# A two-part edit of the layer-norm steps: where epsilon is added, and in what order the last stage normalises

## The chip, the cores and the metric

The kernel runs on all 8 cores of one Trainium2 chip. Each core runs the same program on its own two sequences; the cores exchange nothing. The metric is the device time in microseconds of the slowest of the eight cores, taken as the median of several executions. Of the kernel before there are three: 194.42 us in the median, 193.73 the lowest, 196.31 the highest.

In the text PE is TensorE, DVE is VectorE, ACT is ScalarE, POOL is GpSimd and SP is the engine whose queue issues the DMAs.

## What is computed

The input is `x`, 16 sequences of 512 tokens by 256 channels. Cut to what matters:

```python
def _layernorm(x, axis=-1, eps=1e-05):
    m = jnp.mean(x, axis=axis, keepdims=True)
    v = jnp.var(x, axis=axis, keepdims=True)
    return (x - m) / jnp.sqrt(v + eps)

# attention-like part: a linear recurrence along the sequence
u = einsum('bld,nd->bln', layernorm(x), B)
h[t] = A * h[t-1] + u[t]                      # associative_scan
x = x + layernorm(einsum('bln,on->blo', h, W) + b)
# feed-forward part, with ternary weights w and a scale s for each output
h = silu(tlin(layernorm(x), w1, s1)) * tlin(layernorm(x), w2, s2)     # 256 -> 1024
h = gelu(tlin(h, h1, hs1))                                            # 1024 -> 1024
h = gelu(tlin(h, h2, hs2))                                            # 1024 -> 1024
x = x + layernorm(tlin(h, w3, s3))                                    # 1024 -> 256
```

So each token passes through four layer norms. The kernel numbers them as kinds: 0 on the input, 1 on the output of the recurrence, 2 on the input of the feed-forward part, 3 on its output.

## The kernel before

Each core has two sequences, called tiles t0 and t1. A tile is 512 tokens, held as 4 blocks of 128 tokens (tokens on the partitions, 256 channels along the row). For the matrix products a block is transposed on PE; every f32 operand of the feed-forward part is split into two f16 halves, `hi` and `lo`, so each product is two matmuls (lines 377 and 378).

Every engine has its own list of instructions, written out by hand in the order in which they run, with semaphores between the engines. Nothing is scheduled by a tool: the order in the source is the order on the engine. PE runs, in order: the transposes, the recurrence's input and output products of t0 (`turn`, `drive`, `readout`), the transposes of kind 2 and the `up` products of t0, the `mix` products of t0 with the recurrence of t1 between them, `up` of t1 with the last product (`down_part`) of t0 between, `mix` of t1, and `down_part` of t1. DVE follows with the work on the results, ACT does the activations and casts the weights from f32 to f16 (line 578), POOL works out the layer norm's scale factor.

A layer norm of one block is spread over two engines:

- `statistics` on DVE: `bn_stats` over the row (line 697), then `bn_aggr`, which leaves mean and variance in `mean_var` (line 699).
- `rstd_of` on POOL: `var_plus = variance + eps` (line 338), then `rstd = var_plus ** -0.5` (line 341), each 128x1.
- On DVE again: `normalise` (line 703) computes `(src - mean) * rstd` in one instruction, for kinds 0 and 2 and, in the last stage, for kind 3. Kind 1 needs no subtraction at this place: `mid_stage` (line 754) scales and adds in one instruction and takes the mean off later.

DVE's list is arranged so that another block's work stands between the statistics and the use of the factor where there is such work. At the end of the program there is little: `z_stage` (line 824) scales the block of the last product into `proj` and takes the statistics, `out_stage` normalises (line 703) and adds `x_mid` (line 833), and SP stores the block. For t1 the order is z0, z1, out0, z2, out1, z3, out2, out3, with a small read of the range check between z1 and out0 (line 929).

At the start, `y_stage` (statistics of kind 1), `mid_stage` (the addition and the statistics of kind 2) and `ln2` (line 703) of the blocks of t0 alternate with the two halves of the recurrence (`scan`, line 735). PE needs the blocks of `ln2` for the transposes of line 385, and stands in its list before the transposes of blocks 2 and 3 with all later `up` products behind them. The statistics of kind 0 of t1 are put into the `up` steps of t0 (steps 13 and 14), and the others of t1 into the `mix` steps of t0.

## Time and profile before

| What | us |
|---|---|
| median of 3 executions | 194.42 |
| lowest, highest | 193.73, 196.31 |
| the profiled execution: span of its slowest core (core 4) | 194.9 |
| spans of the other cores | 190.3 to 193.4 |
| PE busy | 184.2 |
| DVE busy | 128.7 |
| ACT busy | 77.8 |
| POOL busy | 29.8 |

The time of a kernel is that of its slowest core, so the profiled execution's own time is its span of 194.9 us, 0.5 us above the median of the three. Engines: busy time counts an instruction from its start to its end, and instructions of one engine overlap a little, so two starts can be closer together than the duration of the first. The views used below are the page's head lines, the list of cores, the timeline of an engine (start, duration, line, operation, output and inputs, and in brackets how long the engine idled before it and who released it), the summary of a tile, and the busy time by stretches.

### The profile page before, as it was taken

How to read it: one execution, taken by the hardware profiler on the slowest of the kernel's cores; microseconds unless marked ns; L12 is line 12 of the kernel's file. 1: busy time of each engine (PE TensorE's matmuls, PEld its weight loads, DVE VectorE, ACT ScalarE, POOL GpSimd, SP SyncE). 2: the span in 40 equal slices, each digit the busy share in tenths (PEclk: the TensorE clock that was granted, in tenths of full speed). 3: DMA queues.
4: the chain of work that ended last, by engine and by line, in shares of the span. 5: the costliest groups of instructions: out<-in, count | busy, mean ns of one | idle time of the engine just before them, and what ended most of it. 6: DMA issues, size and time to landing. Idle time of an engine off the chain costs nothing.

```text
span 194.9 us, 2651 instructions; the slowest of 8 cores (190.3 to 194.9 us)
## 1 busy us (share of the span) xinstructions
PE 184.2 (95%) x966; PEld 105.7 (54%) x966; DVE 128.7 (66%) x326; ACT 77.8 (40%) x126; POOL 29.8 (15%) x79
## 2 busy tenths in 40 slices
PE   7699999999999999999999999999999999999940
PEld 7368687655455674454444666644444444444830
DVE  1533889998299766965997455746889733242781
ACT  3108367875998251141465444822122121232200
POOL 3512352006000014610000000003220000000160
PEclk9856999999999999999999999999999999999997
DMA  5799999997000000000000000000100000000011
GB/s 131 194 313 262 252 336 328 318 346 274 5 0 3 0 0 0 2 0 3 0 0 0 0 3 0 0 0 0 57 27 27 2 0 3 0 0 0 0 59 61
DMA packets 4627, 14.65 MB, mean 75 GB/s; under 512 B 769, under 2 KB 2818, under 8 KB 3202
## 3 DMA queue, kind: packets, MB, share of 16 engines
q1 hardware_dynamic: 4610, 14.44, 23.7%
q8 instruction: 9, 0.15, 0.3%
q14 instruction: 8, 0.07, 0.1%
HBM read 13.39 MB, written 1.05 MB: 74 GB/s over the span
## 4 chain that ended last, share of the span: by engine, by line
PE 87%; DVE 5%; DMA 2%; POOL 2%; issue 1%; POOLq 0%; SPq 0%
PE ffn L377 31%; PE ffn L378 31%; PE ffn L405 2%; DMA x_io<-x_dram 2%; PE attn L377 2%; PE attn L393 2%; PE attn L385 2%; PE attn L476 2%; PE attn L477 2%; DVE stats L697 2%; PE down L476 2%; PE down L477 2%; PE down L378 2%; PE down L377 2%; PE attn L378 2%; PE down L393 2%
## 5 line engine op out<-in xcount | busy, mean ns | idle before, releaser
L377 PE MATMUL ffn<-h_op,w_f 128*128 128x512 f16 x224 | 84.9, 379 | 0.0
L378 PE MATMUL ffn<-h_op,w_f 128*128 128x512 f16 x224 | 84.9, 379 | 0.0
L632 ACT ACTIVATE full<-ffn,mix_scale 128x512 f32<-128x512 f32 x28 | 19.3, 688 | 70.6 <-PE ffn L378 70.6
L807 DVE TENSOR_SCALAR h_op<-full 128x512 f16<-128x512 f32 x32 | 13.6, 425 | 35.7 <-ACT full L632 35.5
L378 PEld LDWEIGHTS ffn<-h_op,w_f 128*128 128x128 f16 x224 | 21.9, 98 | 26.1
L377 PEld LDWEIGHTS ffn<-h_op,w_f 128*128 128x128 f16 x224 | 21.9, 98 | 25.9
L714 DVE SCALAR_TENSOR_TENSOR h_op<-full,h_op 128x512 f16<-128x512 f32 (+1 forms) x56 | 34.3, 612 | 1.3
L338 POOL TENSOR_TENSOR var_plus<-mean_var,eps 128x1 f32<-128x1 f32 x32 | 7.4, 231 | 156.9 <-DVE mean_var L699 156.6
L378 PE MATMUL ffn<-x_op,w_f 128*128 128x256 f16 (+1 forms) x96 | 26.4, 308 | 0.0
L377 PE MATMUL ffn<-x_op,w_f 128*128 128x256 f16 (+1 forms) x96 | 26.4, 308 | 0.0
L341 POOL TENSOR_TENSOR rstd<-var_plus,minus_half 128x1 f32<-128x1 f32 x32 | 19.8, 617 | 2.5
L779 DVE SCALAR_TENSOR_TENSOR full<-ffn,gate_scale,full 128x256 f32<-128x256 f32 (+1 forms) x24 | 13.6, 567 | 8.9 <-ACT full L608 8.8
L608 ACT ACTIVATE full<-ffn,silu_scale 128x256 f32<-128x256 f32 (+1 forms) x24 | 12.9, 539 | 13.3 <-PE ffn L378 13.3
L616 ACT ACTIVATE h_op<-full 128x256 f16<-128x256 f32 (+1 forms) x24 | 11.6, 483 | 3.2 <-DVE full L779 3.1
L378 PEld LDWEIGHTS ffn<-x_op,w_f 128*128 128x128 f16 x96 | 9.4, 98 | 4.7
L377 PEld LDWEIGHTS ffn<-x_op,w_f 128*128 128x128 f16 x96 | 9.4, 98 | 4.6
L692 DVE SCALAR_TENSOR_TENSOR w_f<-w_f 128x2048 f32<-128x2048 f32 x5 | 11.4, 2288 | 0.0
L578 ACT ACTIVATE w_f<-w_f 128x1024 f16<-128x1024 f32 x10 | 10.1, 1056 | 0.0
L692 DVE SCALAR_TENSOR_TENSOR h_op<-h_op,w_f 128x2048 f32<-128x2048 f32 x4 | 9.2, 2289 | 0.0
L578 ACT ACTIVATE w_f<-h_op 128x1024 f16<-128x1024 f32 x8 | 8.0, 1046 | 0.0
L385 PE MATMUL attn<-ident,normed 128*128 128x128 f32 x32 | 5.7, 301 | 2.1 <-DVE normed L703 1.9
L476 PE MATMUL attn<-w_f,h_op 128*128 128x256 f16 x32 | 7.2, 273 | 0.0
(90 smaller groups left out, 203.2 us busy)
## 6 DMA issues: line engine op xcount, KB each, us to landing
w_f<-w_dram SPq DMA_DIRECT2D x5, 1024.0 KB, 25.1
h_op<-w_dram SPq DMA_DIRECT2D x4, 1024.0 KB, 12.4
w_spare<-w_dram SPq DMA_DIRECT2D x2, 1024.0 KB, 23.4
x_io<-x_dram SPq DMA_DIRECT2D x8, 128.0 KB, 13.8
out_dram<-x_io SPq DMA_DIRECT2D x8, 128.0 KB, 2.0
bw_sb<-bw_dram SPq DMA_DIRECT2D x2, 256.0 KB, 4.9
rows_sb<-rows_dram SPq DMA_DIRECT2D x1, 256.0 KB, 15.9
b_row<-rows_dram SPq DMA_DIRECT2D x1, 1.0 KB
```

The costliest lines, as they stand in the source:

```text
L341: pool.tensor_tensor(rstd[:, kind, j:j + 1], var_plus[:, kind, j:j + 1], minus_half[:, :], ALU.pow).then_inc(rstd_done[kind], 1)
L377: pe.matmul(bank, w, hi(op)[:, k, cols], start=start, stop=False)
L378: return pe.matmul(bank, w, lo(op)[:, k, cols], start=False, stop=stop)
L476: pe.matmul(bank, hi(h_op[2])[:, k, j * P:(j + 1) * P], w, start=(k == 0), stop=False)
L578: act.activation(w_f16[:, n * CC:(n + 1) * CC], staged(piece)[:, at:at + CC], ACT.Copy) \
L608: act.activation(full[i % UNIT_BUFS][:, cols], up_banks(t, i)[0], ACT.Silu, scale=silu_scale[:, c:c + 1]).then_inc(silu_done, 1)
L616: act.activation(hi(h_op[0])[:, c, seq], full[i % UNIT_BUFS][:, cols], ACT.Copy).then_inc(h0_hi, 1)
L632: act.activation(full[n % UNIT_BUFS][:, :], mix_bank(t, n)[:, :], ACT.Gelu, scale=mix_scale[:, layer, c:c + 1]).then_inc(gelu_done, 1)
L692: dve.scalar_tensor_tensor(out=staged(n), in0=staged(n), scalar=0.0, in1=w_f16[:, n * WC:(n + 1) * WC], op0=ALU.add, op1=ALU.not_equal, ac ...
L714: dve.scalar_tensor_tensor(out=lo(op)[part], in0=src, scalar=2.0 ** power, in1=hi(op)[part], op0=ALU.mult, op1=ALU.subtract, accum_out=tot ...
L779: dve.scalar_tensor_tensor(out=full[i % UNIT_BUFS][:, cols], in0=up_banks(t, i)[1], scalar=gate_scale[:, c:c + 1], in1=full[i % UNIT_BUFS] ...
L807: dve.tensor_scalar(hi(op)[part], full[n % UNIT_BUFS][:, :], 2.0 ** power, None, ALU.mult).then_inc(g_hi, 1)
```

## The change

Two things are edited, for all four kinds and for the last kind alone.

- `eps` is added on DVE. `statistics` gets a third instruction, a `tensor_scalar` of 128x1 that waits for the aggregate and writes `var_plus`; POOL's own addition is dropped, and it waits for DVE's. The constant tile `eps` is no longer needed; a tile of ones takes its place as the input of the instruction that loads ACT's tables.
- The last stage splits the subtraction from the scaling. `z_stage` takes the mean off `proj` right behind the statistics, with no wait for POOL; `out_stage` waits for `rstd` and does `proj * rstd + x_mid` in one instruction, in place of `normalise` and the addition.

```diff
@@ gpsimd: rstd_of
-                pool.wait_ge(var_done[kind], no)
-                pool.tensor_tensor(var_plus[:, kind, j:j + 1], mean_var[:, kind, j, 1:2],
-                                   eps[:, :], ALU.add).then_inc(var_eps[kind], 1)
                 pool.wait_ge(var_eps[kind], no)
                 pool.tensor_tensor(rstd[:, kind, j:j + 1], var_plus[:, kind, j:j + 1],
                                    minus_half[:, :], ALU.pow).then_inc(rstd_done[kind], 1)
@@ vector: statistics
                 dve.bn_aggr(mean_var[:, kind, j, :], stats[:, kind, j, :]).then_inc(var_done[kind], 1)
+                dve.wait_ge(var_done[kind], block_no(t, j))
+                dve.tensor_scalar(var_plus[:, kind, j:j + 1], mean_var[:, kind, j, 1:2], EPS, None,
+                                  ALU.add).then_inc(var_eps[kind], 1)
@@ vector: z_stage
                     statistics(3, t, j, proj[:, j, :])
+                    dve.tensor_scalar(proj[:, j, :], proj[:, j, :], mean_var[:, 3, j, 0:1], None,
+                                      ALU.subtract).then_inc(z_centred, 1)
@@ vector: out_stage
-                    normalise(3, t, j, proj, proj).then_inc(z_normed, 1)
-                    dve.wait_ge(z_normed, no)
+                    dve.wait_ge(z_centred, no)
                     dve.wait_ge(mid_settled, no)
-                    dve.tensor_tensor(x_io[t.par][:, j, :], x_mid[t.par][:, j, :], proj[:, j, :],
-                                      ALU.add).then_inc(out_ready, 1)
+                    dve.wait_ge(rstd_done[3], no)
+                    dve.scalar_tensor_tensor(out=x_io[t.par][:, j, :], in0=proj[:, j, :],
+                                             scalar=rstd[:, 3, j:j + 1], in1=x_mid[t.par][:, j, :],
+                                             op0=ALU.mult, op1=ALU.add).then_inc(out_ready, 1)
```

The change adds 32 small instructions to DVE (4 kinds, 8 blocks) and takes 32 from POOL; the last stage keeps its number of large instructions on DVE. How that lies in DVE's list in the head of the program, from the second block's `y_stage` to the first `ln2` of t0 (`ffn` is the bank with the output of the recurrence), is seen here. Before:

```order
L697 BN_STATS stats<-ffn 128x6 [waits readout_done]
L699 BN_AGGR mean_var<-stats 128x2 [waits stats_done1]
L754 SCALAR_TENSOR_TENSOR x_mid<-ffn,rstd,x_io 128x256 [waits rstd_done1]
L697 BN_STATS stats<-x_mid 128x6 [waits mid_ready]
L699 BN_AGGR mean_var<-stats 128x2 [waits stats_done2]
L754 SCALAR_TENSOR_TENSOR x_mid<-ffn,rstd,x_io 128x256 [waits rstd_done1]
L697 BN_STATS stats<-x_mid 128x6 [waits mid_ready]
L699 BN_AGGR mean_var<-stats 128x2 [waits stats_done2]
L703 TENSOR_SCALAR normed<-x_mid,mean_var,rstd 128x256 [waits rstd_done2]
```

And in the changed kernel, the same stretch of DVE's list:

```order
L694 BN_STATS stats<-ffn 128x6 [waits readout_done]
L696 BN_AGGR mean_var<-stats 128x2 [waits stats_done1]
L698 TENSOR_SCALAR var_plus<-mean_var 128x1 [waits var_done1]
L754 SCALAR_TENSOR_TENSOR x_mid<-ffn,rstd,x_io 128x256 [waits rstd_done1]
L694 BN_STATS stats<-x_mid 128x6 [waits mid_ready]
L696 BN_AGGR mean_var<-stats 128x2 [waits stats_done2]
L698 TENSOR_SCALAR var_plus<-mean_var 128x1 [waits var_done2]
L754 SCALAR_TENSOR_TENSOR x_mid<-ffn,rstd,x_io 128x256 [waits rstd_done1]
L694 BN_STATS stats<-x_mid 128x6 [waits mid_ready]
L696 BN_AGGR mean_var<-stats 128x2 [waits stats_done2]
L698 TENSOR_SCALAR var_plus<-mean_var 128x1 [waits var_done2]
L703 TENSOR_SCALAR normed<-x_mid,mean_var,rstd 128x256 [waits rstd_done2]
```

Behind every aggregate now stands an instruction that waits for it, so what followed the aggregate at once before now stands behind that wait.

The end of the program on DVE, from the last `z_stage` (`attn` is the bank with the last product) to the last output block. Before:

```order
L824 TENSOR_TENSOR proj<-attn,s_row 128x256 [waits s3_made,down_done]
L697 BN_STATS stats<-proj 128x6 [waits z_ready]
L699 BN_AGGR mean_var<-stats 128x2 [waits stats_done3]
L703 TENSOR_SCALAR proj<-proj,mean_var,rstd 128x256 [waits rstd_done3]
L833 TENSOR_TENSOR x_io<-x_mid,proj 128x256 [waits mid_settled,z_normed]
L703 TENSOR_SCALAR proj<-proj,mean_var,rstd 128x256 [waits rstd_done3]
L833 TENSOR_TENSOR x_io<-x_mid,proj 128x256 [waits mid_settled,z_normed]
```

And changed:

```order
L824 TENSOR_TENSOR proj<-attn,s_row 128x256 [waits s3_made,down_done]
L694 BN_STATS stats<-proj 128x6 [waits z_ready]
L696 BN_AGGR mean_var<-stats 128x2 [waits stats_done3]
L698 TENSOR_SCALAR var_plus<-mean_var 128x1 [waits var_done3]
L827 TENSOR_SCALAR proj<-proj,mean_var 128x256
L835 SCALAR_TENSOR_TENSOR x_io<-proj,rstd,x_mid 128x256 [waits rstd_done3,mid_settled,z_centred] x2
```

Between the last aggregate and the last output there were four large instructions, two of block 2 and two of block 3; now there is a small one and three large ones, and only one large one of block 3 stands behind the wait for POOL.

## Rows read from the trace of the kernel before

**Rows 1.** The page's head: span, and busy time of the engines.

```profile
span 194.9 us, 2651 instructions; the slowest of 8 cores (190.3 to 194.9 us)
...
PE 184.2 (95%) x966; PEld 105.7 (54%) x966; DVE 128.7 (66%) x326; ACT 77.8 (40%) x126; POOL 29.8 (15%) x79
```

**Rows 2.** List of cores: span, mean granted TensorE clock.

```profile
core 0: 191.1 us, clock 0.988
...
core 4: 194.9 us, clock 0.967
```

**Rows 3.** Timeline, core 4, 5 to 7 us, second input block: start, duration, instruction.

```profile
5.67 0.18 DVE L699 BATCH_NORM_AGGREGATE mean_var<-stats 128x2 f32<-128x6 f32 x1
...
5.93 0.27 POOL L338 TENSOR_TENSOR var_plus<-mean_var,eps 128x1 f32<-128x1 f32 x1 [1.61 <-DVE mean_var L699]
6.28 0.55 POOL L341 TENSOR_TENSOR rstd<-var_plus,minus_half 128x1 f32<-128x1 f32 x1
6.30 0.41 PE L385 MATMUL attn<-ident,normed 128*128 128x128 f32 x2 [1.12 <-DVE normed L703]
...
6.87 0.41 DVE L703 TENSOR_SCALAR normed<-x_io,mean_var,rstd 128x256 f32<-128x256 f32 x1 [0.71 <-POOL rstd L341]
```

**Rows 4.** Timeline of DVE, core 4, two small neighbours at 32.8 us.

```profile
32.75 0.15 DVE L761 SCALAR_TENSOR_TENSOR y_shift<-mean_var,rstd 128x4 f32<-128x4 f32 x1
32.82 0.47 DVE L779 SCALAR_TENSOR_TENSOR full<-ffn,gate_scale,full 128x256 f32<-128x256 f32 x1
```

**Rows 5.** Timeline, core 4, 18 to 31 us, DVE, POOL and PE.

```profile
18.59 0.18 DVE L699 BATCH_NORM_AGGREGATE mean_var<-stats 128x2 f32<-128x6 f32 x1
18.69 0.45 DVE L754 SCALAR_TENSOR_TENSOR x_mid<-ffn,rstd,x_io 128x256 f32<-128x256 f32 x1
...
22.20 0.74 DVE L735 TENSOR_TENSOR_SCAN state<-a_sb,state,down 128x256 f32<-128x256 f32 x1
...
25.75 0.48 DVE L754 SCALAR_TENSOR_TENSOR x_mid<-ffn,rstd,x_io 128x256 f32<-128x256 f32 x1
...
28.73 0.76 POOL L341 TENSOR_TENSOR rstd<-var_plus,minus_half 128x1 f32<-128x1 f32 x1
...
29.01 1.00 DVE L703 TENSOR_SCALAR normed<-x_mid,mean_var,rstd 128x256 f32<-128x256 f32 x2
...
30.07 0.44 PE L385 MATMUL attn<-ident,normed 128*128 128x128 f32 x2 [0.16 <-DVE normed L703]
```

**Rows 6.** Timeline, core 4, 48 to 51 us, DVE, ACT and PE.

```profile
48.29 0.41 DVE L703 TENSOR_SCALAR normed<-x_io,mean_var,rstd 128x256 f32<-128x256 f32 x1 [0.51 <-POOL rstd L341]
48.62 0.48 DVE L779 SCALAR_TENSOR_TENSOR full<-ffn,gate_scale,full 128x256 f32<-128x256 f32 x1
...
49.45 1.99 ACT L578 ACTIVATE w_f<-w_spare 128x1024 f16<-128x1024 f32 x2
...
50.64 0.38 PE L377 MATMUL attn<-h_op,w_f 128*128 128x512 f16 x1
```

**Rows 7.** Timeline, core 4, the last stage of t1, DVE and POOL.

```profile
183.76 0.18 DVE L699 BATCH_NORM_AGGREGATE mean_var<-stats 128x2 f32<-128x6 f32 x1
183.93 0.42 DVE L824 TENSOR_TENSOR proj<-down,s_row 128x256 f32<-128x256 f32 x1
...
187.68 0.42 DVE L824 TENSOR_TENSOR proj<-attn,s_row 128x256 f32<-128x256 f32 x1
...
188.59 0.18 DVE L699 BATCH_NORM_AGGREGATE mean_var<-stats 128x2 f32<-128x6 f32 x1
...
189.20 0.74 POOL L341 TENSOR_TENSOR rstd<-var_plus,minus_half 128x1 f32<-128x1 f32 x1
...
189.98 0.41 DVE L703 TENSOR_SCALAR proj<-proj,mean_var,rstd 128x256 f32<-128x256 f32 x1 [0.44 <-POOL rstd L341]
190.42 0.43 DVE L833 TENSOR_TENSOR x_io<-x_mid,proj 128x256 f32<-128x256 f32 x1
```

**Rows 8.** Busy time by stretches, core 4: engines, granted clock, DMA share, GB/s.

```profile
8.00:17.00 9.00, 9.00 (x22) 6.00 (x22) 3.08 (x8) 2.70 (x4) 2.42 (x8) 0.50 1.00 319
```

More of the change, by code:

```diff
@@ L89, in ssm_ffn_kernel @@
         ones = sb("ones", [P, 1])
-        eps = sb("eps", [P, 1])
+        one = sb("one", [P, 1])
         minus_half = sb("minus_half", [P, 1])
@@ L170, in ssm_ffn_kernel @@
         z_ready = sem("z_ready")
-        z_normed = sem("z_normed")
+        z_centred = sem("z_centred")
         out_ready = sem("out_ready")
@@ L318, in _ @@
             pool.memset(ident[:, :], 0.0).then_inc(pool_step, 1)
-            pool.memset(eps[:, :], EPS).then_inc(pool_step, 1)
+            pool.memset(one[:, :], 1.0).then_inc(pool_step, 1)
             pool.memset(minus_half[:, :], -0.5).then_inc(pool_step, 1)
@@ L581, in load_table @@
             def load_table(func):
-                act.activation(table_seed[:, :], eps[:, :], func)
+                act.activation(table_seed[:, :], one[:, :], func)
             def one_pass(exact):
```

## The prediction, as it was made before the changed kernel was run

> **What bounds the kernel now.** I read the page's head first: PE is busy 184.2 of 194.9 us [rows 1]. From 31 us to the last product the timeline of PE has no gap to speak of, so between those points DVE, ACT and POOL cost nothing unless they hold PE up. What is left for a change of the layer norms is the head (before 31 us), the few places in the middle where PE has no margin, and the tail behind PE's last product. The list of cores comes next: core 4 sets the time, with 194.9 us, while core 0 needs 191.1 [rows 2]. The stretches show why: from 8 to 17 us core 4's PE was granted 0.50 of its clock, that is 1.2 and not 2.4 GHz [rows 8], after it had idled 1.12 us ahead of its first transposes [rows 3], and once more ahead of the second pair, for the second input block; on core 0 the clock stayed up. So core 4's timeline is the one to work on. Its chain of waits runs through DMA, DVE, POOL and PE in turn until PE's transposes at 30.07 us [rows 5], then along PE, then through DVE and POOL of the last block [rows 7].
>
> **Unit costs.** Before, the instruction behind an aggregate started 0.10 us after the aggregate's start (18.59 to 18.69) [rows 5]. Now the small addition stands there and waits for the aggregate to end: 0.18, and 0.03 for an instruction that waits for the one in front of it on DVE (190.39 to 190.42) [rows 7], so it starts at 0.21. No 128x1 addition is in DVE's trace; the nearest row is the 128x4 one, which takes 0.15 us and lets the next start after 0.07 [rows 4]. I take both. So every `statistics` holds DVE 0.21 + 0.07 - 0.10 = **0.18 us** longer. Bounds: the next instruction could start 0.04 behind the small one, as one does behind the 1x1 instruction of line 929, for 0.15 in all; or only at its end, 0.21 + 0.15 - 0.10 = 0.26. On the other side POOL's power starts earlier. Before: aggregate's end 5.85, power's start 6.28, 0.43 us [rows 3]; other additions on POOL are 0.08 shorter than the 0.27 of this row, which makes 0.35. Now: 0.03 + 0.15 + 0.08 (5.85 to 5.93, the way from DVE to POOL [rows 3]) = 0.26. So the way to the factor is **0.17 us shorter** (0.09 where it was 0.35). The step is a trade: DVE pays 0.18 each time, and 0.09 to 0.17 comes back only where the factor is waited for.
>
> **Head, step by step, on core 4.**
> - Second input block: DVE waits 0.71 us for the factor, and PE for DVE [rows 3]. Gain 0.17, and PE, then bound by its own work, hands it on to 18.1 us: -0.17.
> - From the second `y_stage` three statistics lie one behind the other on DVE before the first `ln2` (the pieces in the order fence): 3 x 0.18 = +0.54. The second `ln2` had been waiting about 0.05 for POOL and now does not, so the scan at 22.20, for which PE waits [rows 5], comes at -0.17 + 0.54 - 0.05 = +0.32.
> - Blocks 2 and 3: PE's readouts follow the scan, +0.32. The addition of block 2 at 25.75 [rows 5] had waited 0.16 for POOL; two statistics stand ahead of it, but the second starts when PE is done, so only one counts: +0.18 - 0.16 = +0.02. The two `mid_stage` behind it add 2 x 0.18 = +0.36, which puts the pair of `ln2` at 29.01 [rows 5] at +0.70. The second of the pair had waited for the power that ended at 29.49 and started at 29.53, 0.52 behind the first; now it follows 0.33 behind it (as two such neighbours do without a wait), so -0.19. The transposes at 30.07 [rows 5] come at **+0.51**. Everything on PE is behind them.
>
> **Middle.** At `up` steps 13 and 14 four statistics of t1 stand in a row: +0.72 on DVE. The fourth normalisation had idled 0.51 for POOL [rows 6] and need not any longer: +0.21 for the instruction at 48.62. ACT waits for it before it casts the next weights at 49.45, and PE's step at 50.64 [rows 6] starts right behind the first of the two casts (half of 1.99, so 50.45), with a gap of 0.14 in PE's row. So this **+0.21** reaches PE. The statistics in the mixes of both tiles stand where DVE waits for ACT between two `gelu` results and PE runs four banks ahead; they cost nothing, and would cost 0.18 each if that wait were gone. The 32 additions taken from POOL are worth nothing beyond the waits counted; POOL is busy 29.8 us in all [rows 1].
>
> **Tail.** Nothing changes in PE's end. DVE: the centring of block 0 (0.33, start to start) and its small addition (0.18) now stand ahead of z1, which had waited 0.07: z1 at 183.93 comes at +0.44 [rows 7]. A later round on DVE is now 0.46 + 0.46 (product, statistics: half of 187.68 to 188.59 each, rounded) + 0.28 (aggregate and small addition) + 0.33 (centring, start to start as 48.29 to 48.62 [rows 6]) + 0.40 (the joint instruction, 0.48 long [rows 6] less the same 0.08 of overlap) = 1.93. Two rounds and 0.04 for the range check lie between z1 and z3: 3.90, where 3.75 lay before (183.93 to 187.68 [rows 7]): +0.15. So z3, at 187.68 [rows 7], comes at +0.59. From z3 to the end: before 3.17 us (187.68 to 190.85) [rows 7]. Now 0.92 to the aggregate, 0.21 to the small addition, 0.15 + 0.08 to the power, 0.74 for it, 0.04, and 0.48 for the joint instruction (as a same-sized one at 48.62 [rows 6]): 2.62. Gain 0.55. The tail as a whole: **+0.04**. The saving is real at the last block and is paid back ahead of it, because DVE and not POOL is what the four blocks queue for. With 0.55 for the power, as it has without company on DVE [rows 3], the tail would be -0.15; its upper end is rival 3.
>
> The power took 0.74 in place of 0.55 where a DVE instruction with two SBUF inputs had just begun (189.11, power at 189.20 [rows 7]). The Trainium skill, page "SBUF — State Buffer", section "Who interferes with whom", says more: a DVE instruction with two SBUF inputs, or a `tensor_scalar` in a two-port mode, and a GpSimd instruction shut each other out, the second waiting for the whole of the first. The trace agrees that they disturb each other, but with 0.19 us where 0.34 of the DVE instruction was left.
>
> **Sum.** -0.17 + 0.49 + 0.19 (head: +0.51), + 0.21, + 0.04 = +0.76 us. Against the profiled execution: 194.9 + 0.8 = 195.7. That execution lies 0.5 above the median of the three runs, so the median comes to 194.42 + 0.76 = **195.2 us**, +0.4%. Six statistics of the head, four of the middle and four of the tail lie on the path; with the cheap bound (0.03 less each) it is 0.4 less, with the dear one (0.08 more each) 1.1 more. Own range of this case, with the tail's bound: 194.6 to 196.3.
>
> **Rivals.**
> 1. *The start gets faster and DVE has slack after all.* PE idles less for the second block, and the delays I add on DVE could fall into waits that I took for full. For it: core 0, whose second block came early, has DVE waiting for POOL before each of its four input blocks' normalisations, and later for ACT, so it gains twice and loses little. If the head gives 0.0, the middle 0.0 and the tail -0.5: 193.9. Chance 0.2.
> 2. *The clock stays up.* Core 4's PE fell to 1.2 GHz after the gap of 1.12 us [rows 3] and a second one behind it, which shrinks by 0.17. If that were enough, core 4 would do as core 0, up to 3.8 us less [rows 2], while cores 3 and 5 stay at about 193.4: 193.0, with all of them 191. Against it: the gaps come from the DMA, and the first of them, the longer one, is as long as before. Chance 0.08, of it 0.02 for a gain over 2%.
> 3. *The shared port.* If the power in the tail is shut out by the centring and by the joint instruction of block 2 (two SBUF inputs), it starts to count at that one's end: 187.68 + 0.59 + 0.92 + 0.28 + 0.33 + 0.48 = 190.28, + 0.55 + 0.04 + 0.48 = 191.35 in place of 190.85: tail +0.5. Sum +1.2: 195.6. This is the time that the skill's rule in "SBUF — State Buffer" would give. Chance 0.15.
> 4. *A second fall of the clock*, which ends slower. PE's waits at 22 to 30 us grow, the one at 30.07 from 0.16 (and the one ahead of its first pair) by 0.5. If the granted clock fell there, PE, which is full from then on, would do nine microseconds' work as slowly as in [rows 8]: at half clock 9.0 us hold 4.5 us of work, so +4.5. 194.42 + 0.8 + 4.5 = 199.7. It decides from gaps like the one of 1.12 [rows 3] with its follower; mine reach about 0.7 in one piece. Chance 0.05.
> 5. *The change does not do what it says.* The centring could still stand behind the wait; the order shows no wait there, so I give it 0.02, at 195.7.
>
> **Numbers.** The forecast has 0.5. The executions shown spread from 193.7 to 196.3, and that spread stands beside every case. The range that holds 8 in 10 runs from 193.4 (rival 1 and the better part of 2) to 196.5 (forecast with the dear bound, rival 3). Two per cent is 3.9 us, about what a measurement of this kernel can tell from no change: faster by more needs 190.5, only all of rival 2, 0.02; slower by more needs 198.3, only rival 4, 0.05; within 0.93.
>
> **What would show it.** In the new timeline: the small addition at about 0.15 us, starting 0.21 behind the aggregate's start, and the next instruction 0.07 behind it; the power 0.26 behind the aggregate's end; on a core with a late second block the transposes of blocks 2 and 3 later by 0.5 relative to the input's arrival; the step at 50.64 another 0.2 later; from the last z product to the last output 2.6 us and not 3.17, but from the first z product to the last 5.4 and not 4.84. I am wrong if the small addition lets the next one start at once (then the head gains), if it blocks DVE longer than 0.26, or if another core, with its clock up or down, sets the time.

## The result, and the profile after

The changed kernel takes 196.38 us in the median of 20 executions, the kernel before 194.35 us on the same chip. The ratio is **1.006, 95% interval 1.003 to 1.009**. It leaves out the executions that lay over 1.5% above the fastest or had the cores of one die at a lower clock, which is why it is less than the quotient of the medians. That is +1.2 us, where I had forecast +0.76. By the 2% bound it is no change; by its interval it is a loss.

The page of the changed kernel and its list of cores:

```profile
span 196.0 us, 2651 instructions; the slowest of 8 cores (191.3 to 196.0 us)
...
PE 184.2 (94%) x966; PEld 105.6 (54%) x966; DVE 133.1 (68%) x358; ACT 78.0 (40%) x126; POOL 21.6 (11%) x47
```

```profile
core 0: 193.0 us, clock 0.986
...
core 3: 191.3 us, clock 0.986
core 4: 196.0 us, clock 0.964
```

Against [rows 1], PE has the same 184.2 us; DVE has 32 instructions and 4.4 us more, POOL 32 fewer and 8.2 us less. Core 4 is the late one here too, as in [rows 2]. This profiled execution took 197.91 us, 1.9 more than its slowest span, and so it is in the timed executions (1.85 to 1.90 us in the mean for the kernels that have the second pass). The text ahead of the prediction took span and time for the same thing.

Timeline of core 4, second input block (start, duration, instruction; in brackets the idle time ahead and its releaser):

```profile
5.47 0.18 DVE L696 BATCH_NORM_AGGREGATE mean_var<-stats 128x2 f32<-128x6 f32 x1
5.69 0.15 DVE L698 TENSOR_SCALAR var_plus<-mean_var 128x1 f32<-128x1 f32 x1
5.76 0.40 DVE L703 TENSOR_SCALAR normed<-x_io,mean_var,rstd 128x256 f32<-128x256 f32 x1
6.61 0.41 DVE L703 TENSOR_SCALAR normed<-x_io,mean_var,rstd 128x256 f32<-128x256 f32 x1 [0.45 <-POOL rstd L338]
...
5.92 0.65 POOL L338 TENSOR_TENSOR rstd<-var_plus,minus_half 128x1 f32<-128x1 f32 x1 [1.57 <-DVE var_plus L698]
```

The unit costs came as forecast: the small addition takes 0.15 us, starts 0.22 behind the aggregate's start, and the next instruction follows 0.07 later. The power starts 0.27 behind the aggregate's end (5.65 to 5.92), where it was 0.43 [rows 3]. But it takes 0.65 and not 0.55, with the normalisation of line 703 beside it (5.76 to 6.16), where before it began after that one had ended. So only 0.06 of the 0.17 us reaches the second normalisation (5.47 to 6.61 is 1.14, against 5.67 to 6.87 = 1.20 in [rows 3]).

Core 4 at the end of the head, DVE, POOL and PE:

```profile
29.62 0.50 DVE L703 TENSOR_SCALAR normed<-x_mid,mean_var,rstd 128x256 f32<-128x256 f32 x1
...
30.04 0.55 DVE L703 TENSOR_SCALAR normed<-x_mid,mean_var,rstd 128x256 f32<-128x256 f32 x1
...
29.05 0.55 POOL L338 TENSOR_TENSOR rstd<-var_plus,minus_half 128x1 f32<-128x1 f32 x1 [1.15 <-DVE var_plus L698]
29.57 0.86 POOL L352 TENSOR_SCALAR s_row<-rows_sb 128x256 f32<-128x256 f32 x1
...
30.17 0.91 PE L382 MATMUL attn<-ident,normed 128*128 128x128 f32 x4 [0.67 <-DVE normed L703]
...
30.64 0.33 PE L382 MATMUL attn<-ident,normed 128*128 128x128 f32 x1
...
30.91 0.27 PE L374 MATMUL ffn<-x_op,w_f 128*128 128x256 f16 x1
```

These answer to the last rows of [rows 5]. POOL's power is done at 29.60, before DVE gets to the pair of normalisations. PE now waits 0.67 us in one piece for the first normalisation; the transposes of the second block start at 30.64, when the second has ended (30.04 + 0.55), where they started at 30.07 [rows 5]. The second normalisation starts 0.42 behind the first and not 0.33. POOL's 0.86 us instruction on `s_row` runs beside both of them (0.50 and 0.55). Before, only the second had it beside it and took 0.48, while the first took 0.41.

The step ahead of which PE waits for a cast, which was at 50.64 [rows 6]. Before, the product ahead of it started here:

```profile
50.28 0.38 PE L378 MATMUL down<-h_op,w_f 128*128 128x512 f16 x1
```

And changed:

```profile
50.26 1.99 ACT L575 ACTIVATE w_f<-w_spare 128x1024 f16<-128x1024 f32 x2
...
50.85 0.38 PE L375 MATMUL down<-h_op,w_f 128*128 128x512 f16 x1
51.45 0.38 PE L374 MATMUL attn<-h_op,w_f 128*128 128x512 f16 x1 [0.22 <-ACT w_f L575]
```

From start to start this step took 0.36 us before (50.28 to 50.64) and takes 0.60 now: +0.24, with ACT's first cast done at 51.26 (half of 1.99 behind 50.26).

The last stage of core 4:

```profile
184.78 0.16 DVE L698 TENSOR_SCALAR var_plus<-mean_var 128x1 f32<-128x1 f32 x1
184.85 0.34 DVE L827 TENSOR_SCALAR proj<-proj,mean_var 128x256 f32<-128x256 f32 x1
185.11 0.42 DVE L824 TENSOR_TENSOR proj<-down,s_row 128x256 f32<-128x256 f32 x1
...
186.57 0.14 DVE L932 TENSOR_SCALAR fine<-ffn 1x1 int32<-1x1 f32 x1
...
188.88 0.42 DVE L824 TENSOR_TENSOR proj<-attn,s_row 128x256 f32<-128x256 f32 x1
189.33 0.43 DVE L694 BATCH_NORM_STATS2 stats<-proj 128x6 f32<-128x256 f32 x1
189.79 0.18 DVE L696 BATCH_NORM_AGGREGATE mean_var<-stats 128x2 f32<-128x6 f32 x1
190.01 0.15 DVE L698 TENSOR_SCALAR var_plus<-mean_var 128x1 f32<-128x1 f32 x1
190.07 0.34 DVE L827 TENSOR_SCALAR proj<-proj,mean_var 128x256 f32<-128x256 f32 x1
190.33 1.11 DVE L835 SCALAR_TENSOR_TENSOR x_io<-proj,rstd,x_mid 128x256 f32<-128x256 f32 x2
...
190.24 0.59 POOL L338 TENSOR_TENSOR rstd<-var_plus,minus_half 128x1 f32<-128x1 f32 x1 [1.27 <-DVE var_plus L698]
```

From the last z product to the last output it is 188.88 to 191.44, 2.56 us, against 3.17 in [rows 7]. The centring takes 0.34 but holds DVE only 0.26 from start to start, and the power beside it takes 0.59. Behind 191.44 there are 4.56 us to the end of the span (196.0), where core 4 of before had 4.05 (190.85 to 194.9). That stretch is in no term of my sum.

For all runs below I read the same five stretches on each of the eight cores, between starts of instructions in the timelines: from the second `y_stage` (start of its statistics) to the scan that stood at 22.20 in [rows 5]; from that scan to PE's first product behind the transposes of blocks 2 and 3; from there to the first z product; from the first z product to the end of the last output; and from there to the end of the span. The second is longer, up to 10.0, on a core that still waits for its weights there, so its shortest value is given. The last is a mean of eight; it uses the span, which is printed to 0.1 us, so a single value of it is good to 0.05. The others are the same to 0.02 us on all cores, with one exception: on cores whose PE is at half clock in the head, the first is 4.08 in kernels without epsilon on DVE in this place (cores 3 and 4 of the first profile).

| | y to scan | scan to product | to z | last stage | behind it |
|---|---|---|---|---|---|
| before, first profile | 4.28 | 8.14 | 152.49 | 8.01 | 3.82 |
| before, second profile | 4.28 | 8.15 | 152.49 | 8.02 | 3.87 |
| epsilon alone | 4.55 | 8.57 | 152.73 | 8.16 | 4.39 |
| centring alone | 4.29 | 8.14 | 152.49 | 7.74 | 4.79 |
| the change | 4.55 | 8.56 | 152.73 | 7.80 | 4.82 |
| the change again | 4.55 | 8.56 | 152.73 | 7.79 | 4.48 |

### The profile page after: what moved, and what is told of

Its sections match the earlier page's. It is cut to its first block, busy times and chain, and to the rows that moved or that the text cites. A ratio compares the mean times of both kernels' runs of the same rounds, so it can differ in the third digit from the quotient of the medians.

```text
span 196.0 us, 2651 instructions; the slowest of 8 cores (191.3 to 196.0 us)
## 1 busy us (share of the span) xinstructions
PE 184.2 (94%) x966; PEld 105.6 (54%) x966; DVE 133.1 (68%) x358; ACT 78.0 (40%) x126; POOL 21.6 (11%) x47
## 4 chain that ended last, share of the span: by engine, by line
PE 74%; DVE 17%; DMA 2%; issue 2%; POOL 1%; ACT 1%; POOLq 0%; SPq 0%; DVEq 0%
PE ffn L375 28%; PE ffn L374 28%; DVE full L779 3%; DVE stats L694 3%; DVE h_op L714 2%; PE ffn L402 2%; DVE h_op L689 2%; DMA x_io<-x_dram 2%; PE attn L390 2%; PE down L390 2%; PE attn L382 2%; DVE normed L703 2%; PE down L474 2%; PE down L473 2%; PE down L402 1%
## 5 line engine op out<-in xcount | busy, mean ns | idle before, releaser
L338 POOL TENSOR_TENSOR rstd<-var_plus,minus_half 128x1 f32<-128x1 f32 x32 | 18.9, 590 | 168.4 <-DVE var_plus L698 168.4
L473 PE MATMUL down<-w_f,h_op 128*128 128x256 f16 x32 | 7.2, 272 | 0.0
```

The source lines that it names most:

```text
L338: pool.tensor_tensor(rstd[:, kind, j:j + 1], var_plus[:, kind, j:j + 1], minus_half[:, :], ALU.pow).then_inc(rstd_done[kind], 1)
L473: pe.matmul(bank, hi(h_op[2])[:, k, j * P:(j + 1) * P], w, start=(k == 0), stop=False)
```

## The experiments

Two things were to be told apart: which half of the change costs what, and why the stretch behind the last output is longer. All ratios are to the kernel before in the same session.

**1. Epsilon alone.** The last stage stays as before.

```diff
-                pool.wait_ge(var_done[kind], no)
-                pool.tensor_tensor(var_plus[:, kind, j:j + 1], mean_var[:, kind, j, 1:2],
-                                   eps[:, :], ALU.add).then_inc(var_eps[kind], 1)
+                dve.wait_ge(var_done[kind], block_no(t, j))
+                dve.tensor_scalar(var_plus[:, kind, j:j + 1], mean_var[:, kind, j, 1:2], EPS, None,
+                                  ALU.add).then_inc(var_eps[kind], 1)
```

> The first half of the change alone: epsilon on DVE behind each aggregate, last stage as before. Theory A (the loss is DVE's third instruction in every statistics): on a core whose PE hands the blocks over late, from the second y_stage to the scan at 22.2 us of before 4.55 us in place of 4.08; from that scan to the first up product behind PE's second transposes 8.56 in place of 8.14; PE's gap ahead of the step that waits for ACT's cast (50.64 before) 0.37 in place of 0.13; from the first z product of t1 to the end of the last output 8.16 in place of 8.01; from there to the end of the span 3.6 to 4.1 as before. Whole kernel about 1 us slower, ratio 1.003 to 1.008. Rival B (the loss of the changed kernel comes from the last stage's two outputs that now end 0.66 us apart, and the rest is hidden): no measurable difference, ratio under 1.002, though the marks may move.

Measured 194.80 us, ratio 1.001 (0.997 to 1.005). It has the whole loss of head and middle (+0.27, +0.42, +0.24) and +0.15 in the last stage. The ratio alone could not have shown this; the stretches do. Two parts of the expectation failed: the ratio was to be 1.003 to 1.008, and the stretch behind the last output, expected as before, has 4.39 us.

**2. Centring alone.** Epsilon stays on POOL; `out_stage` is the joint instruction.

```diff
+                    dve.wait_ge(var_done[3], block_no(t, j))
+                    dve.tensor_scalar(proj[:, j, :], proj[:, j, :], mean_var[:, 3, j, 0:1], None,
+                                      ALU.subtract).then_inc(z_centred, 1)
```

> The second half alone: epsilon on POOL as before, the last stage takes the mean off early and scales and adds in one. The centring here waits for the aggregate itself. Theory A: head and middle as before (4.08, 8.14, gap 0.13); from the first z product of t1 to the end of the last output about 7.65 in place of 8.01. Theory B on the end of the span: from the last output to the end 4.3 to 5.4 us as in the changed kernel, in place of 3.6 to 4.1, since two stores are again less than 1 us apart; then the kernel is 0.1 to 0.6 slower than before in spite of the shorter last stage. Without B: 0.36 faster, ratio 0.998.

Measured 194.56 us, ratio 1.000 (0.996 to 1.004). Head and middle stand as before; the last stage is 0.27 us shorter (expected 0.36). The last output is earlier, the time is not: the stretch behind it has 4.79 us.

**3. The change once more**, beside the first two.

> The changed kernel itself, as a partner on the same chip. Theory A: the marks of before plus 0.47, 0.42, 0.24 and -0.22. Theory B: from the last output to the end of the span again 4.3 to 5.4 us. If that stretch is 3.6 to 4.1 here, the longer one belonged to the one disturbed execution and not to the kernel. Ratio 1.003 to 1.009.

Measured 194.83 us, ratio 1.003 (0.997 to 1.008), with the same four stretches to 0.01 us.

**4. The last two stores further apart.** The centring alone, and the output of block 2 put between the statistics and the centring of block 3.

```diff
-                z_stage(t1, 3)
+                z_stage(t1, 3, centred=False)
                 out_stage(t1, 2)
+                centre(t1, 3)
                 out_stage(t1, 3)
```

> The last stage's change alone, with one move: for the last block the output of block 2 is put between the statistics and the centring of block 3, so its store starts about 0.3 us earlier, and the last output ends as in the kernel with the centring alone (7.65 behind the first z product). Theory B (two stores close together keep each other back): from the last output to the end of the span shorter than there by 0.2 to 0.4. If the stretch behind the last output has nothing to do with the distance of the stores: unchanged.

Measured 194.12 us, ratio 1.000 (0.995 to 1.004). The outputs were 1.29 us apart, as before (1.31) and not 0.70, but the last stage was 7.92, since the centring now came late and the joint instruction idled 0.54 for POOL (0.22 in the centring alone). The stretch behind was 4.62. So the distance of the last two outputs alone does not explain it. The mean hides two groups of cores: 3.77 and 3.79 on two, 4.26 on one, 4.65 to 5.42 on the other five. They come back below.

**5. The kernel before again**, for a second profile.

> The kernel before, unchanged, profiled a second time. In its first profile the stretch from the end of the last output instruction to the end of the span was 3.61 to 4.05 us over the eight cores (mean 3.82); in the four variants measured so far and in the changed kernel its mean was 4.39 to 4.82. Theory A (the stretch is longer because the last two outputs follow each other faster, so that their stores overlap): here again a mean of 3.7 to 4.0. Rival C (the stretch differs from one execution to the next, whatever the kernel): a mean of 4.2 or more here. The stretches that the changed part touches should stand as in the first profile: 4.28 us from the second y_stage to the scan, 8.15 from there to the transposes, 152.49 from the turn to the last stage, 8.01 for the last stage. Time 194.2, ratio 1.000.

Ratio 1.000 (0.996 to 1.004), stretch 3.60 to 4.16, mean 3.87. The stretch belongs to the kernel and is not chance of the execution.

**6. The last two stores back to back**, in the kernel before.

```diff
-                sp.wait_ge(out_ready, block_no(t, j))
+                sp.wait_ge(out_ready, block_no(t, max(j, J - 1) if t.par and j == J - 2 else j))
```

> The kernel before, but SyncE issues the store of the third block of the second tile only when the fourth block's output is ready, so that the last two stores are issued back to back (128 KB each; before they were 1.31 us apart). Theory A (close stores lengthen the end): last output to the end of the span 4.4 to 4.8 us in the mean, against 3.82; time +0.6 us, ratio 1.003. Rival C (chance of the execution): the mean is where the second profile of before has it, within 0.3 us, and the ratio is 1.000 to 1.002, as the third block's data then only queues in front of the fourth's: 0.38 us at the 345 GB/s that a store of before reached.

Ratio 1.005 (1.001 to 1.009), stretch 4.38 to 4.88, mean 4.57.

**7. One store for the last two blocks**, in the kernel before.

```diff
-                    for j in range(J):
+                    for j in range(J - 2 * t.par):
                         store(t, j)
+                sp.wait_ge(out_ready, block_no(t1, J - 1))
+                sp.dma_start(out[1].rearrange("(j p) d -> j p d", p=P)..., x_io[1][:, J - 2:J, :])
```

> The kernel before, but the last two blocks of the second tile leave in one store of 256 KB, issued when the fourth is ready. If what counts is the data alone, the end comes 0.38 us later than before (128 KB more at 345 GB/s), ratio 1.002. If what counts is that two stores are in flight at once (theory A), one store is not slower than two apart by more than that, and is 0.3 us or more better than the two back to back. If the stretch is chance (rival C), all three kernels lie within 0.4 us of each other.

Ratio 1.002 (0.997 to 1.006). The stretch fell into two groups: 3.94 to 4.08 on six cores, 5.24 and 5.11 on cores 2 and 6. The DMA view says what differs. Of core 0, from 0.6 us ahead of the end of the last output (186.66) to 0.6 behind it (packets, MB, share of the 16 DMA engines):

```profile
q8 instruction: 1, 0.02, 5.2%
```

and of core 2, from 0.6 to 1.8 us behind the end of its last output (187.06), while the store's data move:

```profile
q1 hardware_dynamic: 252, 0.24, 60.6%
q8 instruction: 1, 0.02, 8.7%
```

This is a fetch of instructions: one packet of 16 KB, which holds a DMA engine for 1.0 us (5.2% of 16 x 1.2) in the one case and 1.7 in the other. On the six cores of the first group it starts between 0.45 ahead of and 0.3 behind the end of the last output, on cores 2 and 6 it starts 0.8 and 1.1 behind. On these, 5 to 26 GB/s trickle on for some 1.2 us after the bulk of the store, as if one engine worked off its share late. That gave a new theory F: a fetch of code at the end of the pass, which is there because each engine loads the verdict and branches over the second pass, meets the last store.

**8. Epsilon on VectorE in two places only**: the first tile's input blocks and the very last block, with the centring for all.

```diff
+        def eps_on_dve(kind, t, j):
+            return (kind == 0 and t.par == 0) or (kind == 3 and t.par == 1 and j == J - 1)
```

> The joint instruction and the early centring for all blocks, but the epsilon on VectorE only where VectorE has nothing else to do: the four input blocks of the first tile and the very last block; everywhere else it stays on GpSimd. By my theory the loss of the change in the head and the middle comes from the third small instruction on VectorE in the crowded stages, so here: second y_stage to the scan 4.28 (changed kernel 4.55), scan to the transposes 8.15 (8.56), turn to the last stage 152.49 (152.73), last stage 7.65 (7.80 in the changed kernel, 7.74 with the centring alone: GpSimd's power for the last block starts 0.45 behind the aggregate's start in place of 0.53), first products 0.06 earlier. Rival (the loss comes from any epsilon on VectorE, also that of the input blocks, by GpSimd's altered order): the scan and the transposes as in the changed kernel. Time: span 0.4 us shorter than before up to the last output; ratio 0.998 if the end stretch is as in the kernel before, 1.000 to 1.001 if it is 0.6 to 1.0 longer, as in the centring alone.

Ratio 1.002 (0.998 to 1.005). The stretches: 4.28, 8.14, 152.49, 7.70, and 4.61 behind. The loss of head and middle is gone as theory A says, and the last output comes 0.32 us sooner than before; the stretch behind takes all of it.

**9 and 10. Without the second pass**, before and changed. The exact pass, which these inputs do not ask for, is left out with the load of the verdict and the branch over it; the three go together, so these runs don't tell them apart.

```diff
             one_pass(0)
-            eng.wait_ge(verdict, 1)
-            is_fine = eng.value_load(fine[0:1, 0:1], min_val=0, max_val=1)
-            with eng.If(is_fine == 0):
-                one_pass(1)
```

> The kernel before without its second (exact) pass and without the branch over it: no engine loads the verdict or jumps at the end. Left out is only work that these inputs do not ask for. Theory F (a fetch of instructions, one packet of 16 KB that keeps one of the 16 DMA engines busy for 0.9 to 1.8 us, is caused by GpSimd's jump behind its last power; where it meets the data of the last store, that store's share on the same DMA engine comes about 1 us late): the fetch on queue q8 near the last output is gone, the stretch from the last output to the end of the span is 3.0 to 3.7 us, without a trailing engine on any core. Rival (the spacing of the stores alone): it stays 3.8. Time 0.2 to 0.8 us shorter than before, ratio 0.996 to 0.999.

> The changed kernel without its second pass and its branch (left out as in the one above). Theory F: its stretch behind the last output falls to that of the kernel before without the branch, within 0.3 us on most cores (in the changed kernels with the branch it was 0.7 to 1.0 longer), and the difference of the two in time is what the head, the middle and the last stage make: +0.27 +0.42 +0.24 -0.22 = +0.7 us on a core that the load of the weights does not hold up, about +0.3 in the mean. Rival (spacing of the last two stores, 0.65 us against 1.31): the stretch stays 0.6 to 1.0 us longer than in the kernel before without the branch.

Ratios 0.996 (0.992 to 0.999) and 0.997 (0.994 to 1.000). SyncE's waits in the kernel before (second profile), then without the second pass (engine, line and releaser: us in total, times, longest), core 0:

```profile
SPq L258 <- DMA out_dram<-x_io: 2.2, 1, 2.2
```

```profile
SPq L307 <- DMA out_dram<-x_io: 1.4, 1, 1.4
```

The stretch behind the last output is 2.12 to 2.46 us (mean 2.23) in the one and 2.14 to 2.50 (mean 2.28) in the other. **The changed kernel's longer end is gone**, though its last outputs are as close together as ever. The fetch on q8 near the last output is gone too, from all 16 core profiles. What is left between the two kernels is the head, the middle and the last stage: 4.55, 8.56, 152.73 and 7.80 against 4.28, 8.15, 152.49 and 8.02. The mean span of a core over the timed executions is 190.06 against 189.50 us, +0.56.

**11. GpSimd's jump later**, in the kernel before; **12. GpSimd's jump behind the stores**, in the kernel of experiment 8.

```diff
                         rstd_of(3, t, j)
+                pool.wait_ge(out_ready, block_no(t1, J - 1))        # 11
+                pool.wait_ge(stored[1], 16 * J * (exact + 1))       # 12
```

> The kernel before, with one wait added on GpSimd behind its last power: it goes to the verdict and the jump only when VectorE's last output is ready, 0.9 us later than now. Nothing that computes or stores moves. Theory F: the fetch on q8, which lay -0.5 to +0.5 us from the end of the last output (16 core profiles), comes at +0.8 to +1.5, on the data of the last store (0.8 to 1.6 behind the output); the stretch is 4.6 to 5.2 us in the mean against 3.85, and the time +0.8 us, ratio 1.004. Rival (spacing of the stores): no change, 3.85 and ratio 1.000.

> The joint instruction and the centring for all blocks, epsilon on VectorE only for the first tile's input blocks and the very last block, and one wait more: GpSimd goes to the verdict and the jump only when the second tile's stores are done, as SyncE does. Theory F: no fetch on q8 while the last store's data move; stretch behind the last output 3.6 to 4.2 us if GpSimd's jump runs beside SyncE's (4.61 without this wait), and with the 0.32 that the last stage gains the time is 0.2 to 0.4 us under before, ratio 0.998 to 0.999. If GpSimd's fetch of 16 KB takes longer than SyncE's jump (0.9 to 1.8 us from the last receipt at about +2), the stretch is 4.4 to 5 and nothing is gained. Rival (spacing alone): 4.6.

Both expectations failed. In 11 the fetch stayed where it was (-0.3 to +0.5 us from the end of the last output) and the stretch too: 3.57 to 4.43, mean 3.89, ratio 1.002 (0.998 to 1.005). In 12 it was 4.11 to 5.00, mean 4.64, as without the wait (4.61), ratio 1.002 (0.999 to 1.005). So the fetch is not caused by GpSimd's jump. It follows something else, and the nearest thing is the verdict of line 932 on DVE, for which the engines wait. It starts 5.90 us ahead of the end of the last output in the kernel before, and the fetch then starts 0.2 behind that end in the mean; with the centring alone 4.88 and 0.8; with the change 4.87 and 1.1. The verdict comes later against the output because it stands behind the centring of two blocks, and the outputs come sooner. No run moved the verdict by itself, so this is argued, not shown.

What the fetch does to the stretch can be read from the traces. They have the moment at which the last store landed, counted here from the end of the last output (mean of eight cores, smallest and largest):

| | last store landed | from there to the end of the span |
|---|---|---|
| before, first profile | 2.41 (2.01 to 2.84) | 1.41 |
| epsilon alone | 3.10 (2.52 to 3.56) | 1.26 |
| centring alone | 3.51 (3.13 to 3.81) | 1.26 |
| the change | 3.42 (2.09 to 4.14) | 1.38 |
| the change again | 3.11 (1.89 to 3.79) | 1.36 |
| stores apart (4) | 3.34 (2.40 to 4.16) | 1.28 |
| before, without the second pass | 1.79 (1.72 to 1.98) | 0.45 |
| the change, without the second pass | 1.83 (1.72 to 2.04) | 0.45 |

So the longer end of the changed kernel is a later landing of the same 128 KB store. Where its data are can be seen in the DMA view of core 0 from 0.1 us ahead of the end of the last output, in slices of 0.1 us; the changed kernel without the second pass, then with it:

```profile
GB/s 0 0 0 200 330 360 310 80 0 160 340 350 300 130 0 0 0 0 0 0 0 0 0 0 0 0 0 0 0 0 0 0 0 0 0 0 0 0 0 0
```

```profile
GB/s 0 0 0 180 350 360 300 170 0 150 270 300 310 90 0 0 0 0 80 0 160 10 30 20 20 0 0 0 0 0 10 10 10 10 10 10 20 0 0 0
```

The bulk of the last two stores is through at the same time in both. With the second pass 10 to 30 GB/s, about what one of 16 DMA engines moves, come up to 2.3 us later (80 and 160 are the fetches themselves, of 8 and 16 KB). Without fetches the last packet of the last store ended 1.38 to 1.42 behind the output on all 16 cores. With them, in the ten kernels that store the last two blocks apart, it ended 0.63 to 0.71 us behind the end of the 16 KB packet on 52 of 80 cores. On four others the fetch only began when the store's data were nearly or wholly through, and there the stretch was 3.7 to 4.3. The two groups of experiment 4 split in the same way: 3.77 and 3.79 where the 16 KB packet ended 1.3 behind the output, 4.65 to 5.42 where it ended 2.2 to 3.0 behind. That the fetch and the late share of the store are on the same DMA engine is inferred from these times, as the rows do not name the engine. The epsilon alone has none of the 52 cores, and experiment 6 has a late landing (3.32 in the mean) wherever the fetch lies; how much of the delay is the fetch's in these two is open.

What is shown: the extra time needs the second pass with its verdict and branch (9 and 10), it is time until the last store lands, and it also comes from two stores back to back (6).

## Why the prediction was right, and where it was not

The forecast of a small loss held, with the measured time inside the range. Step by step:

- **Unit costs**: right for DVE (0.22 + 0.07 - 0.10 = 0.19, forecast 0.18) and for the way to the power (0.27, forecast 0.26).
- **Second input block, -0.17**: mis-sized; 0.06. The working took the power at 0.55, but it runs beside the normalisation of the first block and took 0.65. By the Trainium skill, "SBUF — State Buffer", section "Who interferes with whom", of two such instructions on DVE and POOL that need the shared ports the second waits for the whole of the first. The trace agrees that the two engines disturb each other, but with 0.10 us where 0.24 of the normalisation was left.
- **Second `y_stage` to the scan, +0.49**: on core 4 4.08 became 4.55, +0.47. But 4.08 is the value of cores whose PE runs at half clock. On the others 4.28 became 4.55, +0.27: there the first `mid_stage` had waited for POOL's factor, and now it does not. It started 0.28 behind the aggregate and not 0.10, as on core 0 of before:

```profile
13.64 0.18 DVE L699 BATCH_NORM_AGGREGATE mean_var<-stats 128x2 f32<-128x6 f32 x1
13.92 0.48 DVE L754 SCALAR_TENSOR_TENSOR x_mid<-ffn,rstd,x_io 128x256 f32<-128x256 f32 x1
```

In the changed kernel it starts 0.29 behind the aggregate on every core, the small addition included.
- **Scan to the second transposes, +0.19**: mis-sized; +0.42 (8.14 to 8.56). The step that failed is the gain of 0.19 for the second normalisation of the pair. I took 0.33 between the neighbours, and it is 0.42, a gain of 0.10; the second also takes 0.55 where it took 0.48, +0.07; and the pair starts 0.46 later against the scan, not 0.38. POOL's `s_row` stands beside the pair; a run without it was not made.
- **Middle, +0.21**: right, +0.24, through the cast and PE's step as described (0.36 became 0.60). That the other statistics of the middle cost nothing is right too: this stretch grew by nothing else.
- **Last stage, +0.04**: mis-sized; -0.22. Its form was right (first z product to last +0.39 us, 4.84 to 5.23, forecast 5.4; last z product to last output 2.56, forecast 2.62). Each centring holds DVE for 0.26 and not 0.33, and the power takes 0.59, not 0.74. The experiments split it: centring -0.27, epsilon +0.15, and a further -0.09 where both meet (7.80).
- **Behind the last output**: no term; +0.66 (the change again) to +1.0 us (first profile of the change). I ended the sum at the last output and took what follows for fixed; it is the last store, which lands 0.7 to 1.0 us later.
- **The anchor**: the profiled execution of before was not 0.5 above the median. By the 1.9 us that a time has over its span it took about 196.8, some 2.4 above, because core 4 ran at half clock for a while. In a typical execution no core does: in the session of experiments 1 to 4, of 256 core spans of the kernel before under 200 us three had a mean clock under 0.972, and the slowest core is at about 192.2. The sum should have been made on cores with 4.28 and 8.14.

Where the +1.2 us (by the ratio) goes: on a core that does not wait for weights, the head costs 0.27 + 0.42 and the middle 0.24; but most cores wait for the weights' load and cast there, so that in the mean of the eight the head costs less (4.28 + 8.68 = 12.96 against 13.14 in the two kernels without the second pass, +0.18). With +0.24 and -0.22 that leaves about +0.2 from the profiles; the timed executions of that pair say +0.56, and the 0.4 between the two stay open. The longer end adds +0.66 to +1.0, so the parts come to 0.9 to 1.6. The sum was near the result because a missing term and an error of the other sign in the last stage cancelled in part.

**The rivals.** Rival 1 (the start gets faster, slack on DVE) did not happen: the head lost. Rival 2 (the clock stays up) did not happen on core 4 of the changed profile: PE's gap ahead of the second pair fell from 0.62 to 0.36 us, the one ahead of the first was 1.23, and from 8 to 17 us the granted clock was 0.50 (the last number but two), as in [rows 8]:

```profile
8.00:17.00 9.00, 9.00 (x23) 6.26 (x22) 3.33 (x10) 2.64 (x4) 2.06 (x6) 0.50 0.96 279
```

If anything, low clocks were more frequent: a core with a mean clock under 0.972 was in 8 of the 19 executions of the changed kernel under 200 us and in 3 of 11 when it was run again, against 8 of 107 of the kernel before in the three later sessions. The clocks of the kernel before in the first session are not on record, so whether the change does this is open, and with it a part of the difference between 1.006 and 1.003. Rival 3 (the shared port) did not happen in the last stage: the power took 0.59 beside the centring, which has one SBUF tensor as input. The centring alone has the case with two SBUF inputs, on core 0:

```profile
184.22 0.47 DVE L836 SCALAR_TENSOR_TENSOR x_io<-proj,rstd,x_mid 128x256 f32<-128x256 f32 x1
184.23 0.55 POOL L341 TENSOR_TENSOR rstd<-var_plus,minus_half 128x1 f32<-128x1 f32 x1
```

The power starts 0.01 behind the joint instruction and takes 0.55, as without company. The time that the rule of the Trainium skill, "SBUF — State Buffer", section "Who interferes with whom", would have given was 195.6; the last stage, for which it was worked out, gained 0.22 and did not lose 0.5, so here the measurement decides. Rival 4 did not happen: behind PE's wait of 0.67 the granted clock was 1.00 from 20 to 185 us on all eight cores of both profiles of the changed kernel. Rival 5 is out: the centring runs while POOL works.

## What to carry to other kernels

Taking work from the engine that is waited for to the one that is queued for pays only where the second is idle: the same small instruction cost 0.9 us in crowded stages and gave 0.04 in the last block (7.74 to 7.70). Shorten a tail only together with what follows it: here 0.3 us less up to the last output was worth nothing, as the last store landed later, with the code fetches of a pass that is never run among its data. And make the sum on a typical core of a typical execution, not on the one core that had a bad start.

## What the runs showed of the hardware

- A second pass that is never run, with its verdict and branch, costs 1.6 us behind the last output (3.82 and 3.87 to 2.23 in the profiles; ratio 0.996 in time). Of it 0.6 is a later landing of the last store (2.41 to 1.79, first profile of before) and 1.0 stands behind the landing (1.41 to 0.45). One 16 KB packet of instructions held a DMA engine for 1.0 to 1.7 us in the views shown.
- Two stores back to back cost 0.7 us more at the end than the same two 1.31 us apart, when only 0.38 us of data stood in front of the second (with the second pass in the kernel).
- POOL's 128x1 power takes 0.55 us alone and beside the joint instruction, 0.59 beside the centring, 0.65 beside a normalisation, and 0.74 beside the addition of line 833. Why the joint instruction and the addition differ, both with two SBUF inputs, no run shows.
- A core whose PE is held at half clock in the head has a shorter stretch from y to scan in kernels without epsilon on DVE there (4.08 against 4.28). Its first two `y_stage` are 1.1 to 1.7 us apart and not 0.86, so the factor is there when `mid_stage` asks for it: that starts 0.10 and not 0.28 behind the aggregate. This holds on cores 3 and 4 of the first profile and on one core each of four others.
